# Weighing with V in stationary tiles of 64 columns, ones left in tiles of 32, in a transformer layer on eight cores

### Which function is being tuned?

```python
h = _layernorm(x)
qkv = jnp.einsum('bsh,hf->bsf', h, wqkv).reshape(b, s, 3, 16, 64)
q, k, v = rope(qkv[:, :, 0]), rope(qkv[:, :, 1]), qkv[:, :, 2]
logits = jnp.einsum('bqhd,bkhd->bhqk', q / 8, k)
probs = jax.nn.softmax(logits + causal, axis=-1)
ctx = jnp.einsum('bhqk,bkhd->bqhd', probs, v).reshape(b, s, 1024)
x = x + _layernorm(jnp.einsum('bsf,fh->bsh', ctx, wo))
g = _layernorm(x)
x = x + _layernorm(bitlinear(silu(bitlinear(g, w_gate)) * bitlinear(g, w_up), w_down))
```

### Which lines change?

In the branch for the first seven head pairs, the V matmuls take 64 stationary columns (one whole head) and write 64 partitions of ob, where they took 32 columns and wrote 32 partitions. There are 4 of them a step in place of 8. Each moves the same columns of pT as before. The four matmuls with ones that follow keep 32 columns each.

```diff
             if hp < 7:
                 for hf in range(2):
                     vo = (i // 4) * 1024 + hf * 512 + (i % 4) * 128
-                    for q in range(4):
-                        po = pb + (2 * (q // 2) + hf) * w
+                    for a in range(2):
+                        po = pb + (2 * a + hf) * w
                         e.matmul(
-                            ob[32 * q:32 * q + 32, c0:c0 + w],
-                            vS[b][:, vo + 32 * q:vo + 32 * q + 32],
+                            ob[64 * a:64 * a + 64, c0:c0 + w],
+                            vS[b][:, vo + 64 * a:vo + 64 * a + 64],
                             pT[:, po:po + w], start=(i == 0 and hf == 0),
                             stop=(i == 2 * u + 1 and hf == 1),
                             skip_group_check=True)
```

### Where does the old version spend its time?

One profiled execution on the slowest core, in us unless ns is written; L12 is line 12 of the kernel. 1 busy time (PEld: TensorE's weight loads), 2 busy tenths in 40 slices (PEclk: granted clock), 3 DMA queues, 4 the chain that ended last, 5 costly groups with the idle time before them and its releaser, 6 DMA issues.

```text
span 1965.8 us, 47793 instructions; the slowest of 8 cores (1944.3 to 1965.8 us)
## 1 busy us (share of the span) xinstructions
PE 1781.3 (91%) x17388; PEld 939.6 (48%) x17388; DVE 1396.6 (71%) x2002; ACT 935.3 (48%) x1099; POOL 635.7 (32%) x619
## 2 busy tenths in 40 slices
PE   4889999788888889888888897999999999999998
PEld 2444444355555555555555564444444444444443
DVE  6757767688788888788788887656666666655554
ACT  4265564377777667666666665332222222222221
POOL 3535544244545546464546454000000000000000
PEclk8999999899999999999999999999999999999999
DMA  8689886554846243433525253132222222333111
GB/s 277 191 246 289 258 259 207 144 173 129 223 144 151 90 120 111 107 108 86 134 78 141 75 130 82 52 65 54 54 70 54 54 54 57 68 65 64 38 38 54
DMA packets 195736, 235.63 MB, mean 120 GB/s; under 512 B 128284, under 2 KB 154012, under 8 KB 188956
## 3 DMA queue, kind: packets, MB, share of 16 engines
q1 hardware_dynamic: 171320, 129.80, 26.0%
q10 hardware_dynamic: 23040, 100.67, 16.7%
q0 software_dynamic: 1152, 2.10, 0.7%
HBM read 175.82 MB, written 33.90 MB: 107 GB/s over the span
## 4 chain that ended last, share of the span: by engine, by line
PE 70%; DVE 11%; issue 6%; DMA 4%; DVEq 3%; ACT 3%; ACTq 1%; POOLq 1%; POOL 0%; SPq 0%
PE lp L1669 23%; PE dp L1686 11%; PE mp L1478 8%; DVE pm L1117 8%; PE kqp L1386 6%; PE st L1519 4%; PE st L1530 4%; PE ob L1568 4%; PE vp L1404 3%; PE cp L1611 3%; PE ob L1577 2%; DMA xin<-x 1%; DVE pm L1125 1%; DVEq L1133 1%; DMA fold<-mt 1%
## 5 line engine op out<-in xcount | busy, mean ns | idle before, releaser
L928 ACT ACTIVATE pT<-st 128x1024 bf16<-128x1024 f32 x512 | 501.4, 1022 | 278.9 <-PE st L1530 207.1
L1117 DVE TENSOR_REDUCE pm<-mp 128x2 f32<-128x1024 f32 (+2 forms) x376 | 430.2, 1144 | 88.4 <-PE mp L1478 51.5
L1478 PE MATMUL mp<-kS,qS 64*128 64x512 bf16 x1248 | 296.7, 354 | 82.3 <-DVE pm L1117 64.8
L1125 DVE TENSOR_REDUCE pm<-mp 128x1 f32<-128x512 f32 x376 | 255.3, 679 | 48.0 <-PE mp L1501 26.0
L956 ACT ACTIVATE sgb<-lp,pm 128x512 f32<-128x512 f32 x128 | 87.9, 687 | 413.4 <-PE lp L1669 413.4
L1519 PE MATMUL st<-fold,steps_s 64*128 64x512 bf16 (+1 forms) x1152 | 244.8, 371 | 28.7 <-ACT pT L928 10.7
L1530 PE MATMUL st<-qS,kS 64*128 64x256 bf16 (+1 forms) x2304 | 243.9, 267 | 3.0 <-issue 2.9
L1669 PE MATMUL lp<-wgS,xqT 128*128 128x512 fp8e4 x1024 | 243.4, 381 | 3.4 <-DMA xqT<-xq_s 3.4
L1281 DVE SCALAR_TENSOR_TENSOR hbuf<-lp,pm,sgb 128x512 f32<-128x512 f32 x128 | 96.1, 751 | 211.2 <-PE lp L1669 207.3
L1669 PE MATMUL lp<-wuS,xqT 128*128 128x512 fp8e4 x1024 | 241.9, 379 | 0.0
L731 POOL TENSOR_SCALAR wst<-wst,wscl,cc 128x1024 f32<-128x1024 f32 x96 | 114.7, 1195 | 372.3 <-DMA wst<-wgt 143.1
(11 more groups left out here) (154 smaller groups left out, 2498.4 us busy)
## 6 DMA issues: line engine op xcount, KB each, us to landing
xin<-x SPq DMA_DIRECT2D x32, 512.0 KB, 8.1
wab<-wgt ACTq DMA_DIRECT2D x16, 1024.0 KB, 8.5
wab<-wut ACTq DMA_DIRECT2D x16, 1024.0 KB, 7.9
wdS<-wdt ACTq DMA_DIRECT2D x32, 512.0 KB, 4.2
wst<-wgt ACTq DMA_DIRECT2D x32, 512.0 KB, 4.8
wst<-wut ACTq DMA_DIRECT2D x32, 512.0 KB, 3.7
wst<-wdt ACTq DMA_DIRECT2D x32, 512.0 KB, 4.3
kt<-ro SPq DMA_DIRECT2D x32, 256.0 KB, 6.4
```

The lines of the kernel that those rows point to most:

```text
L928: e.activation(pT[:, pb:pb + 1024], st[:, pa:pa + 1024], AF.Exp, scale=0.125).then_inc(s_exp, 1)
L1117: e.reduce_max(bass.AP(pm, po, [[64, 128], [8, 2]]), bass.AP(mp, 0, [[1536, 128], [512, 2], [1, wid]]), axis=AX).then_inc(v_mx, 1)
L1125: e.reduce_max(pm[:, po:po + 1], src, axis=AX).then_inc(v_mx, 1)
L1478: i = e.matmul(buf[:, o:o + w], qS[b][lo:hi, s * 128:(s + 1) * 128], kS[b][lo:hi, ko:ko + w], start=(hf == 0 or half == 1), stop=(not tail ...
```

### What were the times without the change?

| | before |
|---|---|
| median of 3 runs | 1965.37 us (1961.44 to 2131.78) |
| profiled execution, its time | 1967.37 us |
| its span (slowest core) | 1965.8 us |
| spans of the eight cores | 1944.3 to 1965.8 us |
| granted TensorE clock by core | 0.982 to 0.988 |
| PE busy | 1781.3 us (91%) |
| PEld busy | 939.6 us (48%) |
| DVE busy | 1396.6 us (71%) |
| ACT busy | 935.3 us (48%) |
| weighing with V, L1568 | x4032, first start 366.0, last 1127.4 us |
| weighing with ones, L1577 | x2016, first start 366.1, last 1127.5 us |

### What happened to the run time?

New time over old: 1.0211, so slower.

| | before | after |
|---|---|---|
| median of all executions (4 each) | 1964.34 us | 2008.91 us |
| ratio after / before, 95% interval | | 1.0211 [1.0184, 1.0238] |
| profiled execution, its time | 1967.37 us | 2001.25 us |
| its span (slowest core) | 1965.8 us | 1999.7 us |
| PE busy, whole span | 1781.3 us | 1860.9 us |

The kernel became slower by 2.1%; the interval, 1.8 to 2.4%, is clear of zero. The stage of the change runs from the first weighing to the first weighing of the last head pair, on each core by its own bounds. It grew by 36.3 us; before and behind it nothing changed by as much as 1 us.

What follows compares the result with a forecast made beforehand. The prediction took TensorE and VectorE together to limit the attention stage. It added about 48 us for changes of tile shape to 1965 us, all else unchanged, giving about 2013 us, range 1961 to 2048 us.

Steps and rivals of the forecast that it cites:

- TensorE loses little in this stage but the waits on VectorE's reductions, 52.7 us: Attention stage, 366 to 1128 us: TensorE busy 656.16 of 762 us, losing little except 52.7 us waiting on VectorE's reductions.
- streaming does not shrink: V matmuls, attention stage: two 64-column tiles side by side still take two rounds, 0.22 us, as four 32-column tiles did.
- fewer matmuls and loads are worth about nothing: Attention stage: 2016 V matmuls and 2016 weight loads go, worth about nothing because rounds already run back to back.
- a change of columns alone costs what a change of rows and columns cost: Between V and ones: 0.10 to 0.11 us per change, 756 changes, 76 to 83 us of TensorE; about 3 in 4.
- 60% of it reaches the end: Attention stage: of the 76 to 83 us added to TensorE, 60% lengthens the kernel, about 48 us.
- the rest falls into waits on VectorE: Attention stage: the part of the added TensorE time not reaching the end falls where TensorE already waited for VectorE.
- A fixed share: Attention stage: one share, 60%, applied to all the added TensorE time, giving about 48 us.
- The way to end at 1964 us: Rival, attention stage: a change of columns alone costs nothing, time stays 1964 us; no own chance, within 2% given 0.36.

### Why was the prediction right?

The main cause is shown: TensorE loses about 0.1 us at each switch between tiles of 64 and tiles of 32 columns, and the change put three such switches into each of 252 pairs of steps. That added about 77 us to TensorE's busy time. Its idle time fell by 40 us, of which about 25 were waits on VectorE and about 10 long pauses for instructions, which went with half of the V matmuls. So the stage became 36 us longer in the profiled execution, and by the ratio the kernel lost 41 us. Means over the eight cores of the profiled executions, in the attention stage up to the last head pair:

| kernel | width changes added | PE busy us | more than before | PE idle us | stage us | ratio to before |
|---|---|---|---|---|---|---|
| before, 32 for both | 0 | 654.1 | | 97.9 | 752.0 | |
| 64 for both, ones of one key half only | 0 | 650.9 | -3.2 | 90.0 | 740.9 | 0.9959 |
| changed, order V, V, ones, ones | 252 | 676.4 | 22.3 | 73.8 | 750.2 | 1.0002 |
| changed | 756 | 730.8 | 76.7 | 57.5 | 788.3 | 1.0211 |
| V half in 32, half in 64 | 1008 | 756.7 | 102.6 | 48.6 | 805.3 | 1.027 |

Busy time goes with the number of changes, 0.09, 0.10 and 0.10 us each (22.3 / 252, 76.7 / 756, 102.6 / 1008), and not with how many matmuls are wide. Against the kernel with 64 columns for both, which has the same V matmuls as the changed one, it is 0.10 to 0.11 us each (25.6, 79.9 and 105.8 us).

Point by point:

- That TensorE loses little in this stage but the waits on VectorE's reductions, 52.7 us: a wrong reading. It was idle for 106 us of the 762 on that core, and the reductions were half of it; the rest was mainly pauses booked as issue, exp and fold. On it rests the share taken below.
- That streaming does not shrink: right. With 64 columns for both, V still took two rounds, 0.25 us to the next group.
- That fewer matmuls and loads are worth about nothing: right for the rounds, wrong for the stage. With 64 columns for V and ones, and so without gaps, the stage was 11.1 us shorter and the kernel 0.4% faster (0.9959 [0.994, 0.9978]). Pauses above 1 us for which the profile shows no wait fell there from 10.2 to 0.4 us per core, and to 0.2 us in the changed kernel; before, each of them ended just after a late packet of instructions had landed. That kernel has 3024 matmuls fewer than the one before; that the pauses were waits for instructions is read from the traces, and no run tested it alone.
- That a change of columns alone costs what a change of rows and columns cost, 0.10 to 0.11 us, 76 to 83 us in all: this was argued from gaps where the number of rows changed too, and it held: 76.7 us of busy time. Single gaps in the timeline read 0.11 and 0.12 us, and with the medians over the eight cores the 756 places come to about 85 us (an estimate); why the busy time grew by less is open. The Trainium skill, TensorEngine Tiling (Array Packing), section Key Properties, says that "Changing tiling mode (not just tile) drains the TensorE". The Trainium skill, TensorEngine Tiling (Array Packing), section Available Configurations, lists 128 rows by 64 columns and 128 by 32 as two configurations. The traces agree that such a change costs time, and show its length: going from tile to tile within one width shows no gap, going between the widths shows 0.11 to 0.12 us.
- That 60% of it reaches the end, about 48 us: somewhat too much. The ratio makes it 41 us (2.11% of 1964.34), 54% of 76.7, and in the profiled executions the stage grew by 36.3 us, 47%. Inside the stage idle time fell by 40.4 us.
- That the rest falls into waits on VectorE: only in part. Averaged over the cores, TensorE's waits on the reductions fell from 60.2 to 35.5 us, 24.7 of the 40.4. Waits on ScalarE's exp fell from 11.5 to 7.8, and issue time from 13.1 to 2.7, which is not a gap swallowed but the pauses for instructions that went. With VectorE's reductions cut to 64 columns, which takes the waits on them away, the change cost 42 us between the profiled executions and not the 75 to 90 that this step would have asked for. The stage kept 66% of the added busy time there and 47% with full reductions, so these waits do hide a part.
- A fixed share was the wrong form for this term. Measured from the kernel with 64 columns for both, the first 25.6 us of busy time (V of both steps first, then ones of both) made the stage 9.4 us longer (37%), with 1008 matmuls with ones more; the ratios say 8 us. From there to the kernel as changed, 54.4 us more made it 38 us longer (70%), and 25.9 us more with a fourth change per pair made it 17 us longer (66%). The first gaps cost less than the later ones. Measured from the kernel before, the first step seems to cost nothing (1.0002 [0.9974, 1.003]), since fewer instructions made up for it. That 60% came near the 54% is in part luck: it was applied to the waits on VectorE alone, and the gain from fewer matmuls, set at nothing, pulled the result down, by up to some 10 us (an estimate from the pauses).
- The way to end at 1964 us, tiles of another width going on without a pause, did not happen: each trace with mixed widths shows the pause.

What stays open: why the 64-column kernel without changes of width is faster by 11.1 us in the stage, of which the long pauses for instructions would explain 9.8; and why the busy time grew by 68.0 us, not 76.7, in the pair with short reductions, where the medians of the gaps are the same. The granted clock over the stage, mean of the eight cores, was 0.980 of 2.4 GHz with short reductions and V in 32, 0.989 with V in 64; with full reductions it was 0.982 before and 0.985 in the changed kernel. An estimate from these, 0.6% more of some 650 us, is 4 us, about half of that difference. The higher clock does not need gaps: it was 0.990 in the kernel with 64 columns for both, which has none.

### What carries over to other kernels?

Count the places in the instruction order where the shape of TensorE's tile changes, columns alone included, and price each by the start-to-start distance across an existing change, less the streaming of the group before it. Fewer and wider matmuls gain little where narrow ones already run side by side in the same number of rounds, 0.4% here, and by the traces that came from fewer pauses for instructions and not from the rounds; if two widths are needed, group the work by width. How much of a known TensorE cost reaches the end is not a fixed share: less of the first part shows (37% here) than of the later ones (66 to 70%), so compare the cost with all of the engine's idle time in the stage, whoever causes it. Before calling a cost free, compare with a kernel that differs in as little else as possible: here the kernel before also had more instructions.

### What did the runs show of the hardware that was not expected?

- The pause is the same in both directions and in every order tried: 64 to 32 columns 0.12 us (0.34 in place of 0.22), 32 to 64 columns 0.11 us (0.22 in place of 0.11), with the 128 rows unchanged.
- Long pauses of TensorE stood beside late packets of instructions. Before the change, 32 pauses above 1 us on eight cores, 10.2 us per core in the stage, ended 0.7 to 1.7 us after a packet of the instruction queue had landed that came 9 to 16 us after the one before it (median distance 7.5 us). With 2016 matmuls and their loads fewer, one such pause was left.
- Loads of 64 columns have a longer median than loads of 32 (109 ns against 93 ns in the changed kernel), and it costs nothing where they overlap with matmuls: the kernel with 64 columns for both was not slower than the one with 32.
- Taking two thirds of VectorE's work in the stage away (625 to 202 us) freed only half of TensorE's idle time there (97.9 to 49.8 us); waits on ScalarE's exp rose from 11.5 to 21.1 us and those on the fold transfers from 5.1 to 11.5 us.
